# Two-layer graph network: GpSimd's gathers wait for their own landings in place of ScalarE's casts, and the sum of missed edges moves to chunk 41

## The edit

GpSimd's wait for ScalarE's casts ahead of gathers 0, 2, 4 and 6 of a chunk is taken out. In its place GpSimd waits ahead of gather 0 until the last gathers of the chunk before have landed, and ahead of gather 4 until the first four gathers of its own chunk have landed and ScalarE has copied out all products of the chunk three before. Apart from that, the sum of missed edges moves from the middle of chunk 44 to the end of chunk 41 and to a free column of bank 3, VectorE copies it one step earlier in its pass, and TensorE no longer waits there for the flag.

```diff
+            def landed(i, c, s):
+                if isinstance(c, int):
+                    return sum(16 * (CH // 2 - (TAKE_FROM <= n < TAKE_TO)) for n in range(s, c + 1, SLOTS))
+                return i * (GATHERED - 16) + (GATHERED - 16 * (s >= TAKE_FROM))
+
             def gather_chunk(r, n, in_step=True, last=False, one_taken=True):
                 c, s = r * AHEAD + n, n % SLOTS
...
                 pool.wait_ge(z_done, c * 2 + 2)
                 for t in range(TAKEN if one_taken else CH):
-                    if in_step and t % GROUP == 0:
-                        pool.wait_ge(adj_kept, c * GPC + (t // GROUP + 1 + KEPT - LEAD * GPC))
-                    if t == 0 or in_step and t % GROUP == 0:
+                    if in_step and t == 0:
+                        before, slot = r * (AHEAD // SLOTS) + (n - 1) // SLOTS, (n - 1) % SLOTS
+                        pool.wait_ge(gathered[slot][1], landed(before, c - 1, slot))
+                    elif in_step and t == CH // 2:
+                        pool.wait_ge(gathered[s][0], (r * (AHEAD // SLOTS) + n // SLOTS) * GATHERED + GATHERED)
+                        pool.wait_ge(zsb_ready, c * 2 + (1 - LEAD))
+                    if t == 0 or in_step and t == CH // 2:
                         pool.sem_inc(begun, 1)
...
-                    if sums_missed and t == CH // 2:
-                        pe.wait_ge(missed_ready, 1)
-                        pe.wait_ge(taken_kept, TAKES)
-                        nc.tensor.matmul(ps[0:1, 7, 0:1], missed_row[:, 0:1], ones[:, 0:1],
-                                         start=True, stop=True).then_inc(missed_summed, 1)
...
                 count_edges(par, whot[:, par, :, :]).then_inc(whot_used, 1)
+                if sums_missed:
+                    pe.wait_ge(missed_ready, 1)
+                    nc.tensor.matmul(missed_ps, missed_row[:, 0:1], ones[:, 0:1],
+                                     start=True, stop=True).then_inc(missed_summed, 1)
...
-                      takes_next=(c + 1 < TAKE_TO), sums_missed=(c == NCH - 2 * SLOTS))
-                if c == NCH - 2 * SLOTS:
-                    pe.wait_ge(flag_ready, 1)
+                      takes_next=(c + 1 < TAKE_TO), sums_missed=(c == FEW_FROM - 3))
...
-                    if keeps_flag and par == 1:
-                        dve.wait_ge(missed_summed, 1)
-                        nc.vector.tensor_copy(missed_any[0:1, 0:1], ps[0:1, 7, 0:1]).then_inc(flag_ready, 1)
...
                         dve.wait_ge(t_ready, before + 3)
+                    if keeps_flag and par == 0:
+                        dve.wait_ge(missed_summed, 1)
+                        nc.vector.tensor_copy(missed_any[0:1, 0:1], missed_ps).then_inc(flag_ready, 1)
```

More of the change, by code:

```diff
@@ L97, in gnn_two_layers @@
     assert N == PN * NT and NB <= 4 and BLK == 4 and D == 3 and NK == 8 and NAB == 7 and NB * TPP >= NT > (NB - 1) * TPP
-    assert NCH // STEP == NT + 1 and GPC == 4 and GPC % MANY == 1 and (FEW_FROM - 1 + GPC - 1) % MANY == 1
+    assert NCH // STEP == NT + 1 and GPC == 4 and GPC % MANY == 1 and (FEW_FROM - 1 + GPC - 1) % MANY == 1 and FEW_FROM % STEP == 0
     assert all(N - (T - (FINAL - 2 * (NB - 1 - b)) * CH) * (WIN - 1) >= b * TPB * PN for b in range(1, NB))
@@ L242, in gnn_two_layers @@
         iota_p = tile_starts[:, 0:WIN]
+        missed_ps = ps[0:1, 3, 2 * RW + C:2 * RW + C + 1]
         xt_ps, xroot_ps = ps[0:C, 2, 2 * RW:2 * RW + PN], ps[0:PN, 3, 2 * RW:2 * RW + C]
```

## The program it belongs to

```python
def _L0_gnn_ref(x, edge_attr, W, root, gamma, beta, edge_index):
    src, dst = (edge_index[0], edge_index[1])
    weights, idx = _spline_basis(edge_attr)          # [E, 8] each
    B = jnp.zeros((Etot, S)).at[jnp.arange(Etot)[:, None], idx].add(weights)
    xj = x[src]
    z = (B[:, :, None] * xj[:, None, :]).reshape(Etot, S * x.shape[1])
    msg = z @ W.reshape(S * x.shape[1], W.shape[2])
    agg = jax.ops.segment_sum(msg, dst, num_segments=x.shape[0])
    cnt = jax.ops.segment_sum(jnp.ones((Etot,)), dst, num_segments=x.shape[0])
    out = agg / jnp.maximum(cnt, 1.0)[:, None] + x @ root
    ...   # batch norm, elu

def _L1_gnn_ref(node_feats, edge_feats, src, dst, W1, b1, W2, b2, bn_gamma, bn_beta):
    msg = node_feats[src] + edge_feats
    agg = jax.ops.segment_sum(msg, dst, num_segments=n_nodes)
    h = jax.nn.relu(agg @ W1 + b1) @ W2 + b2
    ...   # batch norm

x = _layernorm(x + _L0_gnn_ref(x, edge_attr_3, ...), axis=-1)
x = _layernorm(x + _L1_gnn_ref(x, edge_attr_64, src, dst, ...), axis=-1)
```

## Baseline

| what | value |
|---|---|
| time, median of 3 runs | 800.76 us (793.19 to 801.58) |
| the profiled execution's own time, and its span | 799.5 us, 797.6 us |
| TensorE busy | 613.0 us, 77% |
| VectorE busy | 446.3 us, 56% |
| ScalarE busy | 378.5 us, 47% |
| GpSimd busy (gathers) | 376.6 us, 47% |
| chain that ended last | TensorE 56%, VectorE 15%, "issue" 15% |
| mean granted TensorE clock, of full speed | 0.824 |

### Profiler output for the unedited kernel

One profiled execution on the slowest core, in us unless ns is written; L12 is line 12 of the kernel. 1 busy time (PEld: TensorE's weight loads), 2 busy tenths in 40 slices (PEclk: granted clock), 3 DMA queues, 4 the chain that ended last, 5 costly groups with the idle time before them and its releaser, 6 DMA issues.

```text
span 797.6 us, 16667 instructions
## 1 busy us (share of the span) xinstructions
PE 613.0 (77%) x4159; PEld 455.8 (57%) x4160; DVE 446.3 (56%) x1622; ACT 378.5 (47%) x663; POOL 376.6 (47%) x382
## 2 busy tenths in 40 slices
PE   4276796677787877887877978787886878879984
PEld 2255675565565666665655766665665766744533
DVE  5755564444454545454544645355555457677965
ACT  7254563455554545564545545455552313434034
POOL 6745654365654456455555555455556564000000
PEclk9998877778988788778879688788986667869998
DMA  6412232223232323233232323233221241000001
GB/s 123 105 51 67 55 89 83 53 56 87 57 86 54 85 56 88 54 83 82 61 90 54 85 56 87 57 83 86 57 69 39 45 84 29 2 0 1 1 1 40
DMA packets 89134, 48.70 MB, mean 61 GB/s; under 512 B 76252, under 2 KB 77667, under 8 KB 89069
## 3 DMA queue, kind: packets, MB, share of 16 engines
q1 hardware_dynamic: 75949, 35.40, 17.9%
q0 software_dynamic: 11968, 12.28, 6.9%
q10 hardware_dynamic: 1152, 0.16, 0.2%
HBM read 46.86 MB, written 0.93 MB: 60 GB/s over the span
## 4 chain that ended last, share of the span: by engine, by line
PE 56%; DVE 15%; issue 15%; another core or an unknown queue 6%; ACT 3%; DVEq 2%; ACTq 0%
PE ps L682 14%; PE ps L600 14%; PE ps L637 13%; PE ps L622 5%; DVE pair L1688 3%; PE ps L616 2%; DVE pair L1305 2%; DVE agg L1320 2%; PE ps L606 2%; DVEq L1315 1%; DVE ohp L1309 1%; PE ps L590 1%; PE ps L627 1%; DVE whot L1296 1%
## 5 line engine op out<-in xcount | busy, mean ns | idle before, releaser
L527 POOL DMA_INDIRECT rows<-in_x,idx x374 | 375.3, 1004 | 297.7 <-ACT adj L1009 170.4
L600 PE MATMUL ps<-pair,ohp 128*125 128x500 bf16 x416 | 197.0, 476 | 55.7 <-issue 16.7
L1009 ACT CAST adj<-ps 125x500 f32 x208 | 123.5, 594 | 216.8 <-remote 114.9
L682 PE MATMUL ps<-whot,rows 128*128 128x108 f32 x816 | 207.3, 340 | 24.8 <-issue 24.5
L637 PE MATMUL ps<-xs,u 125*128 125x192 bf16 x1050 | 162.2, 280 | 61.2 <-issue 53.8
L682 PEld LDWEIGHTS ps<-whot,rows 128*128 128x128 f32 x816 | 169.1, 244 | 40.0 <-issue 33.2
L1320 DVE TENSOR_TENSOR agg<-agg,ps 128x24 f32 x416 | 75.7, 182 | 187.9 <-remote 154.3
L996 ACT ACTIVATE u<-u,own 128x768 uint8<-128x768 uint8 (+1 forms) x168 | 152.6, 959 | 34.4 <-DMA u<-codes_scratch 34.4
L637 PEld LDWEIGHTS ps<-xs,u 125*128 125x128 fp8e4 x1050 | 104.9, 114 | 109.8 <-issue 94.0
L1305 DVE TENSOR_SCALAR pair<-iota_h,comb 128x500 bf16<-128x500 int16 x416 | 123.9, 360 | 62.8 <-issue 30.4
L1309 DVE TENSOR_SCALAR ohp<-iota_h,srcp 128x125 bf16<-128x125 int16 x416 | 109.7, 273 | 3.8 <-issue 3.8
(11 more groups left out here) (211 smaller groups left out, 393.2 us busy)
## 6 DMA issues: line engine op xcount, KB each, us to landing
u<-codes_scratch SPq DMA_DIRECT2D x42, 400.0 KB
rows<-in_edge_attr SPq DMA_DIRECT2D x51, 256.0 KB
rows<-in_x,idx POOLq DMA_INDIRECT x374
x_now<-in_x SPq DMA_DIRECT2D x25, 31.2 KB
adj<-in_x SPq DMA_DIRECT2D x1, 700.0 KB
xs<-in_x SPq DMA_DIRECT2D x1, 700.0 KB
out<-u SPq DMA_DIRECT2D x3, 224.0 KB
adj<-in_edge_attr SPq DMA_DIRECT2D x1, 576.0 KB
```

The source lines that it names most:

```text
L527: pool.indirect_dma_start(rows[:, s, t, 0:C], None, x, bass.IndirectOffsetOnAxis(ap=idx[:, at:at + 1], axis=0)).then_inc(gathered[0][0] if ...
L600: return nc.tensor.matmul(m_ps[0:PN, bank_of(phase, g), 0:PAIRS], ohp[:, par, t, :], pair[:, par, t, :], start=(n == 0), stop=(n == GROUP ...
L682: last = nc.tensor.matmul(z_ps[:, half, at:at + ZW], rows[:, s, t, :], whot[:, par, t, :], start=True, stop=True)
L1009: nc.scalar.copy(bass.AP(adj, offset=start, ap=[[NT * NA, PN], [NA, NT], [1, GWIN]]), m_ps[0:PN, bank_of(phase, g), 0:PAIRS].rearrange("p ...
```

## A guess before measuring

GpSimd's cycle, some 11.9 us a chunk, was taken as the floor. Saving 0.9 us over about 43 chunks is 39 us, of which a little over half, 22 us, was counted: 779 us, range 752 to 804.

## Measured

Slower: a run takes 2.9% more time than it did.

| | before | after |
|---|---|---|
| median time | 801.82 us (792.50 to 812.01) | 822.53 us (815.43 to 824.88) |
| ratio after to before | | 1.0292, 95% interval 1.0247 to 1.0337 |
| profiled execution, and its span | 799.5 us, 797.6 us | 836.08 us, 834.1 us |
| GpSimd busy | 376.6 us | 370.0 us |
| TensorE busy | 613.0 us | 614.5 us |

The change made the kernel 2.9% slower.

What follows compares the result with a forecast made beforehand.

Steps and rivals of the forecast that it cites:

- no engine was full: Between 100 and 640 us, where the chunks repeat, no engine is full; TensorE is busy 82 of 100 us.
- the engines stood in time with the gathers: VectorE stands 5.41 us ahead of its window adds, resuming 1.29 us after seven gathers; such waits total 154 us.
- register reads are held up: Engines that read places into registers stall because a backlog of gathers holds up those reads.
- bursts of four and three would hold the engines less: Seven gathers split by a landing; reads still held up in part of each burst, so 22 of 39 us counted.
- The price of a pause: GpSimd's wait for a landing, twice a chunk: about 1.7 us each with the restart, traffic being over by 413.5 us.
- Today's chunk: The chunk before the change, from 56 gathers at seven to a chunk between 300 and 400 us: 12.5 us.
- GpSimd's cycle would be the floor: GpSimd's chunk after the change, 11.6 us or some 11.9 with longer gathers, stands above TensorE's own work of 10.3 us.
- The other side: Slower case: landings take 2.5 us or more, GpSimd's cycle is 13.3 us, TensorE starves, 826 us; slower by over 1%: 0.18.
- a loop to be broken: GpSimd waits 170 us for ScalarE's casts, themselves late through the gathers' backlog; the change was to break this.

## Afterwards

### Why the prediction was wrong

The main cause is the two waits for landings. GpSimd sits through each of them in full, 3.09 and 2.31 us in every chunk (means of chunks 9 to 41), so its cycle for a chunk grows to 13.9 us, longer than the 12.9 us that TensorE took for a chunk before. GpSimd becomes the floor, and TensorE waits for rows. With the landing waits added to the casts' waits, which stayed in, the kernel took 1.0526 times the time of before and TensorE waited for rows in the same way; with nothing of the change but the moved sum of missed edges it took 0.9931 times (0.9850 to 1.0012).

Taking the landing waits out again does not win the time back, because the waits for ScalarE's casts are missing too: with neither kind of wait the kernel took 1.0447 times the time of before, and the engines stood still behind unbroken runs of seven gathers.

- **That no engine was full, and that the engines stood in time with the gathers: right.** VectorE's standing ahead of its window adds ended 1.29 us after a run of gathers in the trace before. With three of seven gathers left out in 40 chunks, and neither kind of wait, the kernel took 695.25 us, against 824.56 with all of them; a part of that is TensorE's higher granted clock, 0.91 against 0.80 from 300 to 400 us.
- **That register reads are held up: wrong.** A read from SBUF into a VectorE register is about as short before as after, and the longest took 0.71 us where VectorE stood for 5.41. The instructions of the line that reads window places, between 100 and 600 us (duration min/median/max in ns), before:

```profile
L1315 DVEq TENSOR_LOAD <-base x311: 2/301/710, 100.7 to 597.5; - x156
```

  and after:

```profile
L1322 DVEq TENSOR_LOAD <-base x294: 208/303/348, 99.8 to 599.7; - x147
```

  What is late is TensorE's signal: with the landing waits out, ScalarE's copy of a transpose began at 345.22 us, 6 us after TensorE ran the transpose at 339.23. In the trace before, 55 of TensorE's 180 recorded semaphore counts from 100 to 600 us come over 1.5 us after the end of their product, 50 of them within 3 us behind a run of gathers; none of ScalarE's or VectorE's does.
- **That bursts of four and three would hold the engines less: borne out, in part.** The waits of ScalarE and VectorE for a releaser that the profile does not know fell from 359.7 to 234.5 us in total, and the longest of them from 100 to 600 us from 6.0 to 4.9. The rest stayed, most of it at three lines with 78.4, 68.1 and 66.5 us, and GpSimd's pauses cost more than was gained.
- **The price of a pause, 1.7 us with the restart: this is the step that failed. The term was mis-sized, and it turned the sum.** It was read from the end of the traffic, 1.2 us after a gather ends, which shows the bytes and not the signal. After the change the pause is 3.09 us in the middle of a chunk and 2.31 us at its end, so GpSimd's cycle is 13.9 us (mean of chunks 9 to 41) and not 11.9: 6.86 us of gathers, five gaps of 0.30 us, 5.40 us of pauses, which make 13.8, and a few longer gaps. With both kinds of wait in the kernel the pauses were 3.16 and 2.35 us and the cycle 14.0. Today's chunk was mis-sized too, the other way: 12.5 us by the gathers of one stretch, where GpSimd's cycle before is 13.0 us over chunks 9 to 41. The pause in the middle was the longer one, and in the stretch from 345 to 375 us it fell among SyncE's loads at up to 294 GB/s; that these loads lengthen it was not tried. TensorE got its rows at 353.25 us there, 2.8 us after the last of four gathers ended on GpSimd. The Trainium skill, "DMA: Bandwidth & Descriptors", section "Anatomy of one DMA — SWDGE (gpsimd) path", puts a fixed cost of about 2.0 us on such a DMA and most of it behind the last byte, in the write's receipt; the trace agrees in kind.
- **That GpSimd's cycle would be the floor: right, but at another size.** Before, rows were asked for 24 to 30 us ahead of use, which looks like room for any pause. A lead helps only while GpSimd's cycle is shorter than TensorE's chunk. At 13.9 us against 12.9 it is longer, and the lead was gone by chunk 10; from there the first four gathers of a chunk ended 2.2 us behind TensorE's start on it (mean of chunks 9 to 41).
- **The other side was named, with its mechanism and nearly its time.** A landing of 2.5 us or more, a starved TensorE and 826 us were given as the way to a slower kernel; it measured 822.53 us. What failed is the choice between the two. That the number came so near is in part luck: it takes a loss of 0.6 us a chunk, where its own 13.3 us against its own 12.5 us is 0.8 us, which over 43 chunks would have made 835.
- **That the casts' waits were only late, a loop to be broken: wrong.** They did hold GpSimd, 170.4 us in total, but they also broke its runs. Against the kernel with the moved sum alone, which keeps them, the kernel with neither kind of wait had 97 signals of TensorE that came over 1.5 us late from 100 to 600 us instead of 52, and ScalarE and VectorE waited 411.3 us instead of 336.7 for releasers that the profile does not know. With the casts' waits at two places in a chunk instead of four, and no landing wait, the kernel took 1.0414 times the time of before (1.0391 to 1.0437). Taking GpSimd's waits away altogether did not speed it up.

Open: what in the chip holds the engines while gathers are issued without a break. The traces show when it ends, 1.3 to 2.1 us after the last gather of a run in the two stretches shown, and that it is TensorE's signals that come late; as the profile models the ends of TensorE's products, a product that itself ends late is not told apart from a late signal. That the length of a run is what counts is argued, not shown: in the kernels with runs of seven, the runs also begin at the same point of each chunk, and in the kernel before 236 of 271 gathers already stood in runs of six or more.

### What to carry to other kernels

A wait for one's own DMA, put between issues, adds its whole landing to the issuing engine's cycle. Add that cycle up with the landing up to the signal, from a row where someone waits for it, and compare it with the consumer's period before trusting a lead. A wait that looks like a loss on an engine with time to spare may be what keeps that engine from disturbing the others; take it out alone first.

### What the runs showed of the hardware that was not expected

Gathers issued back to back cost the other engines far more than GpSimd's busy time suggests: leaving out 120 of them gave 1.08 us of the kernel's time for each gather of 1.24 us, TensorE's higher clock included, on an engine that is busy 47% of the span. With runs of seven, ScalarE, VectorE and TensorE stood together for about 5 us in one chunk.

Of the three engines' signals only TensorE's come late, and not once the gathers are over. In the kernel before, TensorE's semaphore counts are recorded up to 6.4 us after the end of their product between 100 and 600 us, and at most 0.05 us after it from 5 us behind the last gather on. ScalarE's and VectorE's are recorded within 0.02 us between 100 and 600 us, among the same gathers.

In the last chunks after the change, from 640 to 690 us, TensorE's granted clock was 0.50 of full speed, its lower level, 1.2 GHz; before, when the gathers ran until 674.9 us, it was 0.77 in the same stretch. TensorE had waited for rows twice in each of these chunks after the change. A pair of products of rows and weights took 0.60 to 0.76 us there, where those from 357 to 363 us took 0.40 to 0.47.
